# Last stage of a four-layer graph network: ACT's square roots of a chunk pair placed ahead of both maxima of the next pair

### What does this kernel compute?

```python
agg = jax.ops.segment_sum(msg, dst, num_segments=N) + b
mean = jnp.mean(agg, axis=0)
var = jnp.mean(jnp.square(agg - mean), axis=0)
y = (agg - mean) * jax.lax.rsqrt(var + BN_EPS) * gamma + beta
return jax.nn.relu(y)
...
x = _layernorm(x + _L3_gnn_ref(x, edge_index, ...), axis=-1)
```

### Which lines change?

In a pass of `nodes3` on ACT, the maximum of chunk c + 2 moves from ahead of the two square roots to behind them. ACT's order becomes two squares, two square roots, two maxima. The instructions, their operands, the semaphores they wait on and all other engines' programs stay as they were.

```diff
                 for s in range(2):
                     act.wait_ge(s_mb, c + s + 1 + NC)
                     act.activation(sqb[s], stg[s], ACT.Square, scale=H ** -0.5).then_inc(s_qb, 1)
-                if more:
-                    relu3(c + 2, 0)
                 for s in range(2):
                     act.wait_ge(s_va, c + s + 1 + 2 * NC)
                     act.activation(sm3[s][2], sm3[s][1], ACT.Sqrt, bias=epsc).then_inc(s_sd, 1)
                 if more:
+                    relu3(c + 2, 0)
                     relu3(c + 3, 1)
```

### Where does the old version spend its time?

The page is one execution under the profiler, slowest core; times in us unless marked ns, Lnnn a source line. Parts: engine busy times, 40 slices in busy tenths (PEclk is TensorE's granted clock), DMA queues, the critical chain, the costliest instruction groups (busy, mean ns, idle before and its releaser), DMA issues.

```text
span 3795.8 us, 68891 instructions
## 1 busy us (share of the span) xinstructions
PE 2238.4 (59%) x17741; PEld 1850.7 (49%) x17742; DVE 2402.1 (63%) x6724; ACT 683.1 (18%) x1680; POOL 1855.7 (49%) x1973
## 2 busy tenths in 40 slices
PE   3657899940058666776589522344588822333587
PEld 2456899940036555665355322334477711233454
DVE  6454555568877666777388845555677745556667
ACT  1310000025522111121145400000133300000043
POOL 0257776620048888888300077777200077777300
PEclk9755555555555576777799855555555555555698
DMA  3744444321167788998354211111011111111013
GB/s 104 246 121 119 118 121 107 95 61 54 54 135 132 131 153 153 162 164 134 101 183 154 95 19 19 19 19 18 14 31 29 31 22 19 19 19 19 9 29 72
DMA packets 593863, 313.58 MB, mean 83 GB/s; under 512 B 481512, under 2 KB 547095, under 8 KB 593784
## 3 DMA queue, kind: packets, MB, share of 16 engines
q1 hardware_dynamic: 499144, 266.59, 25.9%
q0 software_dynamic: 94080, 45.66, 10.8%
q10 hardware_dynamic: 560, 0.40, 0.0%
HBM read 185.76 MB, written 126.71 MB: 82 GB/s over the span
## 4 chain that ended last, share of the span: by engine, by line
DMA 12%; DVE 12%; issue 11%; PE 7%; POOL 5%; ACT 3%; DVEq 1%; POOLq 1%; ACTq 1%; SPq 0%
DMA A<-tab,idx 12%; POOL A L731 4%; PE psum L1393 2%; PE psum L1441 2%; PE psum L1472 1%; ACT A L1064 1%; DVE A L1917 1%; DVE A L1909 1%; DVE A L1906 1%; POOL idx L721 1%; ACT X L1093 1%; DVE A L2231 1%; DVE A L2320 1%; DVE A L2234 1%; DVE A L2141 1%
## 5 line engine op out<-in xcount | busy, mean ns | idle before, releaser
L731 POOL DMA_INDIRECT A<-tab,idx x1176 | 1139.5, 969 | 418.0 <-issue 281.6
L822 POOL DMA_INDIRECT agg<-ACC x392 | 613.2, 1564 | 154.2 <-issue 129.4
L1857 DVE TENSOR_TENSOR ACC<-ACC,psum 128x98 f32 (+5 forms) x1176 | 357.6, 304 | 372.7 <-PE psum L1242 188.7
L1242 PE MATMUL psum<-A 128*128 128x49 f32 x2320 | 522.6, 414 | 68.7 <-DVE A L1830 43.9
L1393 PE MATMUL psum<-A,oneh 128*128 128x48 bf16 x6960 | 346.5, 214 | 363.0 <-DVE A L1847 358.8
L1242 PEld LDWEIGHTS psum<-A 128*128 128x128 f32 x2320 | 505.6, 330 | 85.6 <-DVE A L1830 55.5
L1393 PEld LDWEIGHTS psum<-A,oneh 128*128 128x128 bf16 x6960 | 323.7, 116 | 375.7 <-issue 375.7
L721 POOL COPY idx<-gsrc 128x4 int32 (+1 forms) x294 | 59.8, 203 | 687.2 <-DMA tab<-ACC 348.7
L1390 PE MATMUL psum<-oneb,oneh 128*128 128x1 bf16 x1160 | 176.7, 179 | 356.4 <-DVE A L1847 353.6
L1390 PEld LDWEIGHTS psum<-oneb,oneh 128*128 128x128 bf16 x1160 | 137.8, 119 | 369.6 <-issue 340.0
L1833 DVE TENSOR_SCALAR oneh<-iota,relc 128x256 bf16<-128x256 f16 (+2 forms) x784 | 204.0, 328 | 101.4 <-DVE ACC L1857 61.2
(11 more groups left out here) (330 smaller groups left out, 4007.9 us busy)
## 6 DMA issues: line engine op xcount, KB each, us to landing
agg<-A SPq DMA_DIRECT2D x196, 200.0 KB
ACC<-agg SPq DMA_DIRECT2D x112, 350.0 KB, 5.2
A<-srcrow SPq DMA_DIRECT2D x49, 512.0 KB
A<-tab,idx POOLq DMA_INDIRECT x1176, 2.4
tab<-ACC SPq DMA_DIRECT2D x49, 324.0 KB, 2.2
tabh<-oneh SPq DMA_DIRECT2D x28, 504.0 KB, 2.9
A<-relrow SPq DMA_DIRECT2D x49, 256.0 KB
ACC<-tabh SPq DMA_DIRECT2D x15, 720.0 KB
```

The source lines that it names most:

```text
L731: pool.indirect_dma_start(to(g * Q + k), None, table[:, :], bass.IndirectOffsetOnAxis(ap=idx[:, g, k:k + 1], axis=0)).then_inc(s_ga[g * Q ...
L822: pool.indirect_dma_start(aggs[k][:, :], bass.IndirectOffsetOnAxis(ap=tgt[o][:, k:k + 1], axis=0), osum[o][:, k, 0:C1], None, compute_op=A ...
L1242: mm = pe.matmul(psum[:, 2 * g + k // 2, at:at + C0], oneh0[:, g * Q + k, tile[w]], gat[:, g * Q + k, 0:C0], start=True, stop=True)
L1857: link(V.tensor_tensor(a, a, ps, ALU.add))
```

### How long did it take before?

| | |
|---|---|
| median of 3 runs | 3795.72 us (3795.12 to 3799.6) |
| profiled execution, own time | 3797.52 us |
| its span | 3795.8 us |
| mean granted TensorE clock, as a share of full | 0.618 |
| busy, share of span: PE / DVE / ACT / POOL | 59% / 63% / 18% / 49% |
| last stage (passes with L2340) | from about 3650 us to the end |
| 20 us of that stage (3720 to 3740): PE / DVE / ACT busy | 16.07 / 16.77 / 7.59 us |
| DMA share in the same 20 us | 0.38 |

### What did the forecast say?

The prediction took the ring of DVE and TensorE to bound the passes, with TensorE's chain taking over. At 0.25 us net in a usual pass and 0.35 us in slow ones, 13 x 0.27 = 3.5 us off 3795.7 gave 3792.2 us, range 3785.5 to 3796.5.

### Faster or slower?

Run time stayed within half a per cent, down by 0.31%.

| | before | after |
|---|---|---|
| median of 16 runs each | 3799.33 us (3795.12 to 3801.34) | 3787.16 us (3783.71 to 3790.72) |
| ratio, 95% interval | | 0.9969 (0.9962 to 0.9977) |
| profiled execution: span | 3795.8 us | 3788.9 us |

The ratio is worth 11.8 us (8.7 to 14.4), the medians differ by 12.2 us. The forecast of 3792.2 us lies in the same direction and its range held the time, but the gain is more than three times the 3.5 us that the sum gave. The forecast was counted off the 3795.7 us of three runs; over 16 runs the kernel before took 3799.33 us.

The account below looks back on a forecast made before the run.

Parts of the forecast that it names:

- the 3.5 us that the sum gave: Over the 13 passes of the last stage: 13 x 0.27 us saved, taken off 3795.7 us.
- ring between DVE and TensorE: In 13 passes of some 9.6 us, DVE and TensorE wait for each other; net 0.25 us won in a usual pass.
- the reciprocals move forward but most of that is not kept: DVE's reciprocals and scaling start 0.8 to 1 us earlier, but the means still wait for both halves of TensorE's last matmuls.
- TensorE's chain would take over: After the change TensorE's chain, not DVE's, sets the time of the passes, giving 3792.2 us.
- the whole idle 1.13 us a pass: DVE's idle time between sums of squares and reciprocals; all of it won would be 14.7 us, and 3781 us.
- the second mean can start 0.35 us earlier: DVE's second mean in a pass starts at about 3712.15 instead of about 3712.5.
- 0.1 us of it is lost because the first maximum starts late: ACT's first maximum, behind the second root, starts some 0.1 us late and the matmuls pass it on; usual passes only.
- the clock was held fixed: Passes with residual matmuls of 4.21 us instead of 2.52 stay in the sum, each gaining 0.35 us.
- 8 more slow passes: Strongest way to slower: residual matmuls in slow clock stretches, 1.69 us more each, about 3806 us; slower had chance 0.04.
- the outcome held likeliest: Whole kernel's time within 0.2% of before, chance 0.75, against 0.21 for faster by over 0.2% and 0.04 for slower.

### Why the direction was right and the size too small

Three words first. A pass is one round of the last stage over two chunks; a residual group is the eight matmuls at the start of its TensorE work that put X into PSUM; the gap is TensorE's idle time ahead of them, its only one in a pass.

**The main cause.** Placing ACT's two square roots ahead of both maxima made the kernel about 12 us faster, in two parts. Some 4.4 us come from a shorter ring between DVE and TensorE, 9.23 us a pass instead of 9.58. The larger part, 6.7 to 8.4 us, comes from TensorE's clock: in the old order 4 or 5 of 13 residual groups ran for 4.21 us instead of 2.52, at a lower granted clock; with TensorE's gap cut from 1.97 to 1.60 us a pass, none did. Two experiments and two second traces tie this to the gap. With the old order and only the gap filled (the four small matmuls that add beta issued twice, gap 1.40 us, pass still 9.58 us) the slow groups vanished and the kernel took 3793.86 us against 3798.9. With the new order and 0.35 us of useless DVE work put into each pass (gap 1.94 us) 4 slow groups came back and it took 3799.02 us against 3798.24: no gain was left that the interval of the ratio (0.9994 to 1.0012) can show. A second trace of the old order had 4 slow groups again, a second trace of the new one none.

The parts add up. Over the passes, from the first mean to the end of the last scaling:

| kernel | gap | slow groups | time of the passes |
|---|---|---|---|
| old order, two traces | 1.97 us | 5 and 4 of 13 | 140.24 and 138.52 us |
| old order, gap filled | 1.40 us | 0 | 131.81 us |
| new order, two traces | 1.60 us | 0 | 127.46 and 127.45 us |
| new order, 0.35 us of delay | 1.94 us | 4 | 138.95 us |

140.24 - 127.46 = 12.8 us = 4.35 us (ring) + 5 x 1.69 us (clock); the medians of the whole kernel differ by 12.2 us. The whole kernel with the gap filled is a weaker witness for the size of the clock's share: it gained 5.0 us (1.1 to 8.0), where the passes give 6.7 to 8.4 us less the 0.56 us that the doubled matmuls cost once. Its direction is clear, its size comes from the traces.

**That the reciprocals move forward but most of that is not kept: right.** The prediction held that the square roots would stop waiting for the first maximum, that DVE would then wait for TensorE's last matmuls instead, and that TensorE's chain would take over. In the trace the wait for the roots fell from 23.1 to 3.2 us over the stage and the means' wait for TensorE rose from 6.0 to 13.7 us. A reader who books the whole idle 1.13 us a pass would get 14.7 us; close to the measured 12, but by the wrong road, for with the clock full in both orders the ring gave 4.35 us.

**That the second mean can start 0.35 us earlier: right; that 0.1 us of it is lost because the first maximum starts late: wrong.** The prediction took 0.1 us off because ACT's first maximum, which reads what the gamma matmuls write, now stands behind the second root. It did start later against its gamma matmuls (1.40 us behind their start instead of 1.33). But the matmuls that read it started 2.26 us behind that same point in both orders (3707.39 to 3709.65 before, 3698.98 to 3701.24 after), for TensorE was still at work on the gamma matmuls. The full 0.35 us was won from each residual group to the next, not 0.25. The whole ring was forecast at 3.5 us for 13 passes and measured at 4.35 us: 12 such rounds of 0.35 us and 0.13 us in the last pass.

**The step that failed: the clock was held fixed.** The prediction saw the 4.21 us residual groups, priced one at 1.69 us, and left their number as it was. It named the clock only as the way to a slower kernel, by 8 more slow passes. The trace of the kernel before already held the other way: 5 slow groups of 13 were 8.4 us that the old order paid, each behind a gap of 1.97 us, and the change shortens that gap. The sum had nothing for this; the runs showed 6.7 to 8.4 us in its place. A page of the Trainium skill bears on it: "TensorE: Matmul & The Clock Gate", Part 1, says that the clock of the array follows how busy TensorE has been, and has two states, 1.2 and 2.4 GHz. By that rule less idling should, if anything, bring back clock, and the traces agree: the granted clock over the passes was 0.93 and 0.94 in the two traces with gaps of 1.97 us and 1.00 with gaps of 1.60 and of 1.40 us. Around one slow group of the old order it was 1.00 in the gap, 0.50 (the lower level) for 3 us of the group's 4.21 us, and 1.00 again behind it. Six passes of the first trace had the same gap and no slow group; why some of the equal passes were slow and others not is left open.

**Why the time still fell within the range: in part luck.** The forecast was counted off 3795.7 us, the median of three runs; over 16 runs the same kernel took 3799.33 us. Had the measured gain of 12 us come off 3795.7 us, the time would have been about 3783.7 us, below the stated range of 3785.5 to 3796.5 us. The low base hid part of the missing clock term, and the outcome held likeliest, within 0.2% at a chance of 0.75, is not what came: the ratio is 0.9969 (0.9962 to 0.9977).

**The profile pair alone understates the gain.** The spans differ by 6.9 us only, where the medians differ by 12.2 us, since the stages ahead of the changed one happened to end 4.6 us later in the profiled run after, and its first pass met a slow clock before its first mean: from the first gamma product to the first mean it took 8.72 us (3647.72 to 3656.44), 7.35 us before (3643.14 to 3650.49). In the second trace after it was 7.34 us.

### What carries over to other kernels?

Where a change shortens TensorE's waits in a loop, look for passes in which the same matmuls take longer at a lower granted clock, and count them as something that the change may give back, not only as a risk. Test it cheaply by issuing a harmless matmul twice in the gap: if the kernel gets faster with more work, the clock is part of the price. And when an engine's wait is removed from a ring in which two engines wait for each other, ask which input the next step needs last; that bounds what is kept. A base of three runs can be off by as much as a small gain: here it was 3.6 us below that of 16 runs.

### What did the runs show of the hardware that was not expected?

- A gap of 1.94 to 1.97 us in a pass of 9.6 us, with TensorE otherwise at work, went ahead of a fall of the granted clock from 1.00 to a mean of about 0.6 over the next group of 4.2 us (0.50 for 3 us of it in the group looked at closely), in 4 or 5 of 13 passes; with gaps of 1.60 us (passes of 9.23 us) or 1.40 us (passes of 9.58 us) none of the 39 groups behind the first ones of three traces took longer than 2.53 us.
- The clock fell in the group behind the gap and not within the gap: it was still 1.00 from 3714.00 to 3714.50 us, with the group starting at 3714.61 us.
- In all three traces that have them, the slow groups come every second or every third pass, 20.8 or 30.4 us apart. Nothing here shows why.
- A shift of 0.35 us in the gap was worth 0.3% of the kernel: putting it back moved the ratio to the kernel before from 0.9969 to 1.0003.
- Four small matmuls (those that add beta) issued again in the gap, 0.57 us of added work a pass, made the kernel 0.1% faster (ratio 0.9988, 0.9979 to 0.9997).
